# Layer-norm statistics by the pair, small loads on ScalarE's queue, bv added in the first turns, half of the first xn on VectorE

## What was changed

The load of x is cut into six groups, so that pairs 2 and 3 come alone. The loads of bq, w8, bv and Wv go from SyncE's queue to ScalarE's, and the wait for bq leaves the product of the weights. VectorE makes the second half of the first xn, takes the statistics of pairs 1 and 2 ahead of the first row maxima, and decodes the weights in two parts, of which the second stands behind these maxima. xb has a place for every pair, and GpSimd fills them in the first six turns, after that turn's xn.

```diff
+XB_AT = ((0, 1), (2,), (3, 4), (5,), (6,), (7,)) + ((),) * 8
-GROUPS = (range(0, 1), range(1, 2), range(2, 4), range(4, 6), range(6, PAIRS))
+GROUPS = (range(0, 1), range(1, 2), range(2, 3), range(3, 4), range(4, 6), range(6, PAIRS))
-        xb = two("xb", [Q, 2, DX])
+        xb = sb("xb", [Q, PAIRS, 2, DX])
# SyncE
             load_x(0)                      # then wk_ts, wq_ts
-            sp.dma_start(bq_s[:], bq).then_inc(wqk_in, 16)
-            sp.dma_start(w8[:], w_t.rearrange("(c p) n -> p c n", p=128)).then_inc(w8_in, 16)
             load_x(1)
             load_ctx_t(0)
-            sp.dma_start(bv_b[:], bv.rearrange("(a n) -> a n", a=1).broadcast_to([Q, DX])).then_inc(bv_in, 16)
+            load_x(2)
             load_ctx(0)
-            sp.dma_start(wv_s[:], wv).then_inc(wv_in, 16)
-            load_x(2)
+            load_x(3)
             load_ctx_t(1)
             load_ctx(1)
+            load_x(4)
             load_ctx_t(2)
-            load_x(3)
+            load_ctx(2)
+            load_x(5)
             # then bias_b and ws_s
-            load_ctx(2)
-            load_ctx_t(3)
-            load_x(4)
-            load_ctx(3)
-            for n in range(4, PAIRS):
+            for n in range(3, PAIRS):
                 load_ctx_t(n)
                 load_ctx(n)
# GpSimd
-                for h in range(2):
+                for h in range(1 if p.n == 0 else 2):      # normalise_1
-                pool.wait_ge(x1_ready, count(p.back(2), 2))
-                pool.tensor_tensor(xb[p.side][:], x_s[:, p.n], bv_b[:].unsqueeze(1).broadcast_to([Q, 2, DX]),
+                pool.tensor_tensor(xb[:, p.n], x_s[:, p.n], bv_b[:].unsqueeze(1).broadcast_to([Q, 2, DX]),
                                    ALU.add).then_inc(xb_ready, 1)
-                run(add_bv, u.back(2))
                 run(add_bias, u.back(5))
                 run(normalise_1, u)
+                for n in XB_AT[u.n]:
+                    add_bv(Pair(0, n))
# ScalarE, behind the table load and ahead of its first turn
+            act.dma_start(bq_s[:], bq).then_inc(bq_in, 16)
+            act.dma_start(w8[:], w_t.rearrange("(c p) n -> p c n", p=128)).then_inc(w8_in, 16)
+            act.dma_start(bv_b[:], bv.rearrange("(a n) -> a n", a=1).broadcast_to([Q, DX])).then_inc(bv_in, 16)
+            act.dma_start(wv_s[:], wv).then_inc(wv_in, 16)
# ScalarE's turns: take_rstd_1(1) in turn 0 ahead of evict_probs_t, then (2) in turn 0, (3), (4), (5) in turns 1 to 3
# VectorE
+            def normalise_first_second():
+                dve.wait_ge(neg_mean_1_ready, 1)
+                dve.wait_ge(rstd_1_ready, 1)
+                dve.tensor_scalar(xn[0][:, 1], x_s[:, 0, 1], neg_mean_1[:, 0, 1:2], rstd_1[:, 0, 1:2],
+                                  ALU.add, ALU.mult).then_inc(first_xn_ready, 1)
                 if in_step(u, 0):
                     take_moments_1(0)
+                    normalise_first_second()
+                    take_moments_1(1)
+                    take_moments_1(2)
                     decode_weights()           # now without w_abs and w_b
-                    take_moments_1(1)
                 run(residual_2, u.back(4), 0)
                 run(row_max, u, 0)
                 run(row_max, u, 1)
+                if in_step(u, 0):
+                    finish_weights()           # w_abs and w_b
+                    take_moments_1(3)
...
-                if in_step(u, 0):
-                    take_moments_1(2)
                 if in_step(u, 1):
-                    take_moments_1(3)
+                    take_moments_1(4)
                 if in_step(u, 2):
                     scale_weight_scale()
-                    take_moments_1(4)
+                    take_moments_1(5)
# TensorE
+                if p.n == 0:
+                    pe.wait_ge(first_xn_ready, 1)      # transpose_x
+                pe.wait_ge(bq_in, 16)                  # make_bqk
-            pe.wait_ge(wqk_in, 48)
+            pe.wait_ge(wqk_in, 32)
```

More of the change, by code:

```diff
@@ L175, in xattn_ffn_kernel @@
         ps_f = ps("ps_f", [128, 512])
-        wqk_in, wv_in, w8_in = sem("wqk_in"), sem("wv_in"), sem("w8_in")
+        wqk_in, bq_in, wv_in, w8_in = sem("wqk_in"), sem("bq_in"), sem("wv_in"), sem("w8_in")
         bv_in, bias_in, ws_in = sem("bv_in"), sem("bias_in"), sem("ws_in")
@@ L189, in xattn_ffn_kernel @@
         eps_ready, ws_ready, w_step = sem("eps_ready"), sem("ws_ready"), sem("w_step")
-        warm_set, second_quant_ready = sem("warm_set"), sem("second_quant_ready")
+        warm_set, second_quant_ready, first_xn_ready = sem("warm_set"), sem("second_quant_ready"), sem("first_xn_ready")
         counted = {"dve": [], "act": [], "pool": [], "pe": []}
@@ L459, in steps @@
                     evict_bqk()
+                    take_rstd_1(1)
                 run(evict_probs_t, u.back(1), 0)
@@ L464, in steps @@
                 if in_step(u, 0):
-                    take_rstd_1(1)
+                    take_rstd_1(2)
                 if in_step(u, 1):
-                    take_rstd_1(2)
+                    take_rstd_1(3)
                 if in_step(u, 2):
-                    take_rstd_1(3)
+                    take_rstd_1(4)
                 if in_step(u, 3):
-                    take_rstd_1(4)
+                    take_rstd_1(5)
                 run(sum_squares, u.back(2), 0)
@@ L526, in residual_1 @@
                 dve.scalar_tensor_tensor(x1[p.side][:, h], ps_o[h][0:Q, DC:DC + DX], row_inv[:, slot:slot + 1],
-                                         xb[p.side][:, h], ALU.mult, ALU.add,
+                                         xb[:, p.n, h], ALU.mult, ALU.add,
                                          accum_out=sum_2[p.side][:, h:h + 1]).then_inc(x1_ready, 1)
@@ L582, in residual_2, with after_step, finish_weights @@
                                          ALU.mult, ALU.add).then_inc(out_ready, 1)
+            def after_step(i):
+                dve.wait_ge(w_step, i)
             def decode_weights():
-                def after(i):
-                    dve.wait_ge(w_step, i)
                 dve.wait_ge(w8_in, 16)
                 dve.tensor_copy(w_bits[:], w8[:]).then_inc(w_step, 1)
-                after(1)
+                after_step(1)
                 dve.tensor_scalar(w_mag[:], w_bits[:], 0x7F, 4, ALU.bitwise_and, ALU.logical_shift_left).then_inc(w_step, 1)
                 dve.tensor_scalar(w_sign[:], w_bits[:], 0x80, 8, ALU.bitwise_and, ALU.logical_shift_left).then_inc(w_step, 1)
-                after(2)
+                after_step(2)
                 dve.tensor_scalar(w_sub[:], w_mag[:], 7.0 * 2 ** 4, 2.0 ** -13, ALU.min, ALU.mult).then_inc(w_step, 1)
-                after(4)
+            def finish_weights():
+                after_step(4)
                 dve.scalar_tensor_tensor(w_abs[:], w_mag[:].bitcast(bf16), 2.0 ** 120, w_sub[:],
                                          ALU.mult, ALU.max).then_inc(w_step, 1)
-                after(5)
+                after_step(5)
                 dve.tensor_tensor(w_b[:].bitcast(u16), w_abs[:].bitcast(u16), w_sign[:],
```

## The program it belongs to

```python
xn  = (x - mean(x)) / sqrt(var(x) + 1e-5)
q   = xn @ Wq + bq;  k = ctx @ Wk + bk;  v = ctx @ Wv + bv
x1  = x + softmax(q @ k.T) @ v                     # no scale in the scores
z   = (x1 - mean(x1)) / sqrt(var(x1) + 1e-5)
s   = max(abs(z), per row) / 448
out = x1 + (fp8(z / s) * s) @ (w_fp8 * w_scale).T + bias
```

## The kernel as it stood

| | |
|---|---|
| time | 79.51 us, median of 2 runs (78.41 to 80.6) |
| the profiled execution: its time, and its span | 79.27 us, 77.5 us |
| VectorE busy | 60.0 us (77%) |
| TensorE busy (matmul) | 58.4 us (75%) |
| GpSimd busy | 48.4 us (63%) |
| ScalarE busy | 47.2 us (61%) |
| granted TensorE clock, 0 to 64 us | full |
| chain that ended last, largest shares | GpSimd 29%, VectorE 16%, issue 16%, DMA 11% |

### Profiler output for the unedited kernel

How to read it: one execution, slowest core, us unless ns; L and a number is a source line. 1 busy time by engine, 2 the same in 40 slices (tenths; PEclk the granted TensorE clock), 3 DMA queues, 4 the chain that set the end, 5 groups by cost and what they waited for, 6 DMA issues and landing times.

```text
span 77.5 us, 1567 instructions
## 1 busy us (share of the span) xinstructions
PE 58.4 (75%) x358; PEld 44.7 (58%) x358; DVE 60.0 (77%) x191; ACT 47.2 (61%) x149; POOL 48.4 (63%) x64
## 2 busy tenths in 40 slices
PE   0989889674996799289999999999998685135400
PEld 0329447533993596179789889888976563131300
DVE  1159941393499699998999999999999999999540
ACT  6023439224546981899997897987996874462000
POOL 4014065009985159956999999995895875958000
PEclk9999999999999999999999999999999999955555
DMA  0789999999999999971004004004003004031034
GB/s 11 194 232 203 250 293 247 288 275 241 251 250 247 312 369 371 343 156 54 13 0 118 8 0 118 4 0 118 4 0 113 14 0 118 0 81 37 21 98 118
DMA packets 9759, 10.79 MB, mean 139 GB/s; under 512 B 1213, under 2 KB 9751, under 8 KB 9751
## 3 DMA queue, kind: packets, MB, share of 16 engines
q1 hardware_dynamic: 9751, 10.70, 52.3%
HBM read 8.86 MB, written 1.84 MB: 138 GB/s over the span
## 4 chain that ended last, share of the span: by engine, by line
POOL 29%; DVE 16%; issue 16%; DMA 11%; ACT 7%; PE 7%; SPq 6%; DVEq 1%; POOLq 1%; ACTq 0%
DMA x_s<-in_x 11%; POOL x1b L350 8%; POOL xc L342 7%; POOL xb L334 6%; DVE stats L490 5%; POOL quant L358 5%; POOL xn L325 3%; ACT probs L413 3%; PE ps_o L691 2%; DVE abs_max L532 2%; PE ps_o L698 2%; DVE moments L495 2%; ACT squares L425 1%; DVE out_scale L551 1%; PE ps_f L717 1%
## 5 line engine op out<-in xcount | busy, mean ns | idle before, releaser
L325 POOL TENSOR_SCALAR xn<-x_s,neg_mean,rstd 112x256 f32<-112x256 f32 x16 | 9.0, 567 | 12.8 <-DVE neg_mean L498 9.4
L691 PE MATMUL ps_o<-probs_t,ctx_s 125*128 125x112 f32 x96 | 13.5, 276 | 3.3 <-ACT probs_t L419 3.3
L691 PEld LDWEIGHTS ps_o<-probs_t,ctx_s 125*128 125x128 f32 x96 | 12.6, 191 | 4.4 <-ACT probs_t L419 4.0
L342 POOL TENSOR_SCALAR xc<-x,sum 112x256 f32<-112x256 f32 x16 | 9.9, 619 | 8.3 <-DVE x L526 8.2
L675 PE MATMUL ps_s<-ctx_ts,tq_t 128*112 128x375 f32 x32 | 11.6, 483 | 1.7 <-issue 1.3
L698 PE MATMUL ps_o<-wv_s,pc_t 128*112 128x256 f32 x32 | 9.8, 388 | 0.7 <-DVE pc_t L505 0.7
L350 POOL TENSOR_TENSOR x1b<-x,bias_b 112x512 f32<-112x512 f32 x8 | 10.3, 1288 | 0.0
L334 POOL TENSOR_TENSOR xb<-x_s,bv_b 112x512 f32<-112x512 f32 x8 | 10.1, 1266 | 0.0
L413 ACT ACTIVATE probs<-ps_s,neg_max 112x375 f32<-112x375 f32 x16 | 9.1, 568 | 1.3 <-DVE neg_max L510 1.1
L358 POOL TENSOR_TENSOR quant<-shifted,magic 112x512 bf16<-112x512 f32 (+1 forms) x8 | 8.9, 1112 | 0.9 <-DVE shifted L564 0.9
L510 DVE TENSOR_REDUCE neg_max<-ps_s 112x1 f32<-112x375 f32 x16 | 8.1, 540 | 1.1 <-PE ps_s L675 1.1
(11 more groups left out here) (54 smaller groups left out, 102.4 us busy)
## 6 DMA issues: line engine op xcount, KB each, us to landing
ctx_ts<-in_ctx_t SPq DMA_DIRECT2D x8, 375.0 KB, 11.0
ctx_s<-in_ctx SPq DMA_DIRECT2D x14, 192.0 KB, 9.1
out<-out_s SPq DMA_DIRECT2D x8, 224.0 KB, 2.3
x_s<-in_x SPq DMA_DIRECT2D x3, 448.0 KB, 11.5
x_s<-in_x SPq DMA_DIRECT2D x2, 224.0 KB, 3.5
ctx_s<-in_ctx SPq DMA_DIRECT2D x1, 336.0 KB
wq_ts<-in_wq_t SPq DMA_DIRECT2D x1, 256.0 KB, 3.5
wk_ts<-in_wk_t SPq DMA_DIRECT2D x1, 128.0 KB, 2.7
```

Source lines behind the costliest of these rows:

```text
L325: last = pool.tensor_scalar(xn[p.side][:, h], x_s[:, p.n, h], neg_mean_1[:, p.n, h:h + 1], rstd_1[:, p.n, h:h + 1], ALU.add, ALU.mult)
L342: pool.tensor_scalar(xc[p.side][:, h], x1[p.side][:, h], CENTRE, sum_2[p.side][:, h:h + 1], ALU.mult, ALU.add).then_inc(xc_ready, 1)
L691: last = pe.matmul(ps_o[h][:, 0:Q], ctx_s[0:KP, p.n, h, j], probs_t[h][:, j], start=j == 0, stop=j == KJ - 1)
```

## Timing with the edit

New time over old: 1.0275, so slower.

The changed kernel takes 81.34 us (median of 11 runs, 80.43 to 82.85) against 79.60 us (10 runs, 78.41 to 81.63): ratio 1.0275, 95% interval 1.0211 to 1.0338. It is slower, outside the predicted range. The ratio compares the fast runs of the two kernels, so it is not the quotient of the medians. The profiled execution took 81.05 us, its span is 79.3 us.

What follows compares the result with a forecast made beforehand. The prediction took VectorE and GpSimd to bound the middle, with the chain of waits through GpSimd. It summed 1.2 us (pair 2's transposes) and 0.7 us (xb) to 1.9 us off 79.5: 77.6 us, between 75.6 and 79.6.

Steps and rivals of the forecast that it cites:

- bq off the weights' wait gain about 0.4 us: At the start: splitting the first xn and no longer waiting for bq before the weights' product gain about 0.4 us.
- VectorE ... the first maximum ... 1 to 2 us later, mostly hidden: At the start: three statistics groups and half the decoding delay VectorE's first maximum 1 to 2 us, mostly hidden before pair 1's scores.
- The strongest way to the other side: At the start: VectorE awaits pair 2's x, two xb delay pair 1's xn; pipeline 2 us later, 81.5 us; slower by over 2%: 0.11.
- 0.5 to 1 us: In the middle: taking xb out of GpSimd's steady turns shortens the chain of waits, counted as 0.5 to 1 us.
- These transposes can follow the scores: 1.16 us: At the start: with pair 2's x loaded alone and earlier, its transposes directly follow pair 1's scores, gaining 1.16 us.

## Afterwards

### Why the prediction was wrong

The prediction was 77.6 us; the kernel takes 81.34 us, 2.75% more than before by the measured ratio. The main cause is that four small loads (bq, the fp8 weights, bv and Wv, 305 KB), moved to ScalarE's queue, hold Wq up, the weight matrix that TensorE's first product needs: Wq takes 7.2 us from issue to landing instead of 3.5, and TensorE's first product begins at 8.92 us instead of 5.55. Moved alone in the kernel before, these loads made it 5.06% slower (83.31 us against 78.92, interval of the ratio 1.0365 to 1.0647), with Wq landing after 7.9 us. Of the delay, 2.2 us goes with bv and Wv; 1.6 us goes with bq and the fp8 weights and with the earlier issue of SyncE's next loads, which no run tells apart. It is not the only cause: two more waits stand behind it, in VectorE's and in GpSimd's order. With bv and Wv back on SyncE's queue and VectorE's order put back, the kernel took 79.34 us against 79.38, no slower than before.

**The step that failed: "bq off the weights' wait gain about 0.4 us".** The prediction saw only that the product no longer waits for bq, and put the loads that now travel beside Wq at nothing; its sum (1.2 us from the transposes of pair 2, 0.7 us from xb) holds no term for them. In its place stand 3.37 us of delay for the product, and 2.19 us more until the first scores, as TensorE had stood idle from 5.17 us and then ran each instruction longer (the projection of x 1.70 us instead of 1.00). The Trainium skill, page "DMA: Bandwidth & Descriptors", section "Issuing engines are not separate DMA queues", says that loads started from different engines run on the same 16 DMA engines and interleave, and that a second issuer saves only issue time. The traces agree: SyncE issues pair 1's x at 2.17 us instead of 3.16, and Wq pays 3.7 us for it.

**"VectorE ... the first maximum ... 1 to 2 us later, mostly hidden".** The step was that VectorE now takes pair 2's statistics ahead of the first row maximum, at little cost. The maximum came 5.57 us later (16.24 against 10.67 us), but in the changed kernel that was Wq's doing, as it follows the first scores (15.31 us) by 0.93 us. The order on VectorE costs more than foreseen when Wq is on time: with the small loads back on SyncE's queue and pair 1's xn freed, the first maximum stood until 15.06 us behind the statistics of pair 2, whose x was there at 11.35 us, and the decoding after them, the second scores began at 20.08 us, and the kernel still took 81.73 us. With this order undone as well, the second scores began at 15.45 us and the runs took 77.59 to 81.21 us.

**The strongest way to the other side** named this order and GpSimd's two xb (the sums of x and bv) ahead of pair 1's xn (its normalised x), with 81.5 us. That its time fits is in part luck, as the mechanism was not the first one at work. But it is there, behind the first: with only the loads put back the kernel took 80.66 us (ratio 1.0253), the first maximum came at 14.01 us, and TensorE waited 2.72 us for pair 1's xn, as the two xb had waited 4.17 us for bv. With loads and VectorE's order both put back, the wait for xn, and a granted clock of 0.57 after it, still kept the second scores at 18.77 us. Each of the three is enough to make the start late, GpSimd's order only where bv lands late; undoing one shows the next.

**"0.5 to 1 us" for xb (x plus bv) out of GpSimd's steady turns.** The size is about right: from the centring of the second pair's x1 to that of the last one's, the changed kernel took 35.89 us (30.33 to 66.22) instead of 36.81 (27.63 to 64.44), 0.9 us less. No run took this part alone, and the rows bear the reason out only in part: from the fourth pair's centring to the seventh's, where three xb of 1.27 us are gone from GpSimd, the time falls only from 17.96 to 17.57 us (41.60 to 59.56 before, 43.77 to 61.34 after). GpSimd waits longer instead, for VectorE's x1 (11.0 us over the whole run against 8.2), and TensorE, which the prediction did not count among the engines that bound the middle, is busy for 8.00 of 8 us from 48 to 56 us in both kernels. The whole pipeline returned 1.3 of the 3.08 us by which its first pair was late, which leaves the 1.8 us of the result.

**"These transposes can follow the scores: 1.16 us".** The transposes of pair 2 do follow the second scores, at 21.14 us, but the scores themselves had moved by 3.83 us. With the loads, VectorE's order and the first two xb all put back, they followed them at 16.77 us instead of 18.70, so the step holds in the rows; what it is worth in the kernel's time is not shown.

### What to carry to other kernels

A load on another queue is not free: before moving small loads to a second queue, find the large load that the first matmul waits for, and keep everything that is needed later from being in flight beside it. In engines that work in order, an operation moved ahead to fill an idle stretch brings its own wait with it (here for x, and for bv), so ask when its input lands, not only how long it takes. And where undoing the suspected part does not bring the time back, look at the next wait in the same stretch before giving up the theory: three parts here each held the second scores late by themselves. An engine whose work is taken away helps only if the others were waiting for it: here GpSimd was freed of 1.27 us a pair, and three pairs in the steady stage gained 0.39 us together.

### What the runs showed of the hardware

- The delay of Wq is more than the bytes of the small loads. At the 182 GB/s moved in the first 8 us, 305 KB are worth 1.7 us, an estimate; Wq was 3.7 us later. The trace's count of its landing semaphore shows how: about nine of the last sixteen parts are there by 5.5 us, when in the kernel before all were, and the other seven come between 6.8 and 8.9 us. Why some parts fall behind was not tried.
- Small VectorE operations stretch beside GpSimd's xb: the extraction of the weights' signs took 1.35 us beside it and 0.28 us in the kernel before, with GpSimd idle. With bq and the fp8 weights alone on ScalarE's queue it took 1.36 us beside xb, and 0.29 us with only VectorE's order put back, where GpSimd was idle. The Trainium skill, page "SBUF — State Buffer", section "Who interferes with whom", says that VectorE in its two-port modes and GpSimd exclude each other for a whole instruction; the rows agree, but no run tried it by itself.
- After an idle stretch TensorE runs longer instructions, and the clock column does not always show it: the projection of x took 1.70 us in the kernel after where the column reads 1.00, and 1.83 us with loads and VectorE's order both put back, where it reads 0.57 and the projection began at 16.11 us. The trace's first clock record begins at 14.71 us in the kernel after and at 6.42 us in the kernel before; ahead of it the column reads 1.00 for want of a record.
